# Down products of two expert layers on f32 operands, and one more block of rows summed by TensorE

### What is the reference?

```python
# layer 0: 8 routed experts (top 2) and 2 shared ones, SwiGLU, hidden size 768
g = einsum('th,eih->tei', x, gate_w); u = einsum('th,eih->tei', x, up_w)
y = einsum('tei,ehi->teh', silu(g) * u, down_w)
out = shared_sum / 2 + einsum('teh,te->th', y_routed, combine)   # combine: normalised top-2 scores

# layer 1: 8 routed experts (top 2), hidden size 768
for e in range(8):
    he = gelu(t @ w1[e].T + b1[e]); ye = he @ w2[e].T + b2[e]
    out = out + cw[:, e:e+1] * ye
return x + out
```

### What was edited?

The hidden rows are kept once, as f32 (`hid`), written by VectorE's product with the gate in the first layer and by ScalarE's Gelu in the second. The down products take them and the f32 weights directly, one instruction where there were three. The remainders of the down weights (`rest_down`, third part of `low`) and of the hidden rows are gone. In the second layer 4 blocks stay in SBUF in place of 3, three of them are summed ahead of the last down product, and the addition of the residual on GpSimd is moved behind the first one-hot rows. The router's `sel` and the operands of its counting products are bf16.

```diff
-    def low(self, po, w, down=(0, IC * D)):
+    def low(self, po, w):
         self.loaded(po, w)
         self.rest(po, w, slice(0, self.tail_at))
         self.rest(po, w, slice(self.tail_at, self.down_at)).then_inc(self.up_low, 1)
-        if down[1] > down[0]:
-            self.rest(po, w, slice(self.down_at + down[0], self.down_at + down[1])).then_inc(self.down_low, 1)
...
-        pe.matmul(y[0:TP, 0:NTILE, :], self.fixed("below"), sel[:, :, :], start=True, stop=False)
+        pe.matmul(y[0:TP, 0:NTILE, :], below, sel[:, :, :], start=True, stop=False)
...
-    LATE = 0 if plan.dense(plan.n_sets - 1) else 3
+    LATE = 0 if plan.dense(plan.n_sets - 1) else 4
     STORED = plan.n_blocks - LATE
...
-        hi = k.sb(ctx, tag + "hi", [128, NB, NP, 3 * CAP], BF16)
-        lo = k.sb(ctx, tag + "lo", [128, NB, NP, 3 * CAP], BF16)
+        hid = k.sb(ctx, tag + "hid", [128, NB, NP, 3 * CAP])
...
             def _(po):
-                if add_in:
-                    po.tensor_tensor(k.H[:, :], k.H[:, :], src[:, :], ALU.add).then_inc(added, 1)
                 po.wait_ge(norm.xt_ready, NTILE)
...
                 po.wait_ge(router.hot_ready, 2)
+                if add_in:
+                    po.tensor_tensor(k.H[:, :], k.H[:, :], src[:, :], ALU.add).then_inc(added, 1)
                 for w in range(low_from, plan.n_sets):
                     choose(w + AHEAD)
-                    after(po, lo_ready, plan.starts(w - 2) if w >= 3 else 0)
-                    eb.low(po, w, (0, IC * D) if w < FIRST_V else (0, down_split))
+                    after(po, h_ready, plan.starts(w - 2) if w >= 3 else 0)
+                    eb.low(po, w)
...
-                            pe.matmul(to, hi[:, r, part, t], dh, start=begin, stop=False)
-                            pe.matmul(to, hi[:, r, part, t], dl, start=False, stop=False)
-                            ins = pe.matmul(to, lo[:, r, part, t], dh, start=False, stop=end)
+                            ins = pe.matmul(to, hid[:, r, part, t], weight(c), start=begin, stop=end)
...
                     if LATE and n == NSTEP - 2:
-                        scatter(0)
-                for i in range(1, LATE):
+                        for i in range(LATE - 2):
+                            scatter(i)
+                for i in range(LATE - 2 if LATE else 0, LATE):
                     scatter(i)
...
-                                ins = act.activation(z, z, ACT.Gelu, bias=f[:, w % eb.slots, at:at + 1])
-                        ins.then_inc(hf_ready, 1)
+                                ins = act.activation(hid[:, n % NB, side, c], k.PS[:, a + side, c], ACT.Gelu, bias=f[:, w % eb.slots, at:at + 1])
+                        ins.then_inc(h_ready, 1)
...
                     if gated:
                         v.wait_ge(act_ready, n + 1)
-                        v.tensor_tensor(k.PS[:, b, 0:wide], sg[:, n % 2, 0:wide], k.PS[:, b, 0:wide], ALU.mult).then_inc(hf_ready, 1)
-                        if not plan.dense(w):
-                            rest_down(w + 1, s, 2)
-                    elif w > 0:
-                        rest_down(w + 1, 0, 1)
+                        after(v, down_mm, n - NB + 1)
+                        v.tensor_tensor(hid[:, n % NB, 0, 0:wide], sg[:, n % 2, 0:wide], k.PS[:, b, 0:wide], ALU.mult).then_inc(h_ready, 1)
                     if w > 0 and s == 0:
                         hots(w + 1)
-                    if w == 0 or not gated:
-                        routing(w, s)
-                    v.wait_ge(hi_ready, n + 1)
-                    after(v, down_mm, n - NB + 1)
-                    if gated:
-                        v.tensor_tensor(lo[:, n % NB, 0, 0:wide], k.PS[:, b, 0:wide], hi[:, n % NB, 0, 0:wide], ALU.subtract).then_inc(lo_ready, 1)
...
+                    routing(w, s)
```

More of the change, by code:

```diff
@@ L918, in __init__ @@
         self.up_low = nc_sem(k, tag + "up_low")
-        self.down_low = nc_sem(k, tag + "down_low")
         self.gate, self.gate_b = gate, gate_b
@@ L986, in __init__ @@
         self.first_routed = 0 if on_softmax else 1
-        self.lg, self.pr, self.key, self.cand, self.rank, self.sel, self.qs, self.place = (
-            k.sb(ctx, tag + n, [TP, NTILE, NE]) for n in ("lg", "pr", "key", "cand", "rank", "sel", "qs", "place"))
+        self.lg, self.pr, self.key, self.cand, self.rank, self.qs, self.place = (
+            k.sb(ctx, tag + n, [TP, NTILE, NE]) for n in ("lg", "pr", "key", "cand", "rank", "qs", "place"))
+        self.sel = k.sb(ctx, tag + "sel", [TP, NTILE, NE], BF16)
         self.oh = k.sb(ctx, tag + "oh", [TP, 2, NTILE, NE])
@@ L996, in __init__ @@
         self.qo = k.sb(ctx, tag + "qo", [TP, NTILE, NOVER])
-        self.late = k.sb(ctx, tag + "late", [TP, NTILE, 3])
+        self.late = k.sb(ctx, tag + "late", [TP, NTILE, NOVER - 1])
         self.more, self.blocks, self.ends, self.shift_by = (k.sb(ctx, tag + n, [128, NE]) for n in ("more", "blocks", "ends", "shift_by"))
@@ L1057, in counts @@
         y = k.PS[:, self.BANK, 0:(NTILE + 1) * NE].rearrange("p (t e) -> p t e", e=NE)
-        ones = self.fixed("ones")
+        ones, below = (self.fixed(name).bitcast(BF16)[:, 1::2] for name in ("ones", "below"))
         pe.wait_ge(k.routes.routes_in, 16)
         pe.wait_ge(self.sel_ready, 1)
-        pe.matmul(y[0:TP, 0:NTILE, :], self.fixed("below"), sel[:, :, :], start=True, stop=False)
+        pe.matmul(y[0:TP, 0:NTILE, :], below, sel[:, :, :], start=True, stop=False)
         pe.matmul(y[0:TP, 1:NTILE, :], ones[:, 0:TP], sel[:, 0:1, :].to_broadcast([TP, NTILE - 1, NE]), start=False, stop=False)
@@ L1244, in experts @@
 def experts(k, tag, cw, eb, on_softmax, src, spread, out=None, gain=None, gain_rows=None, add_in=False, b2=None,
-            column=None, low_from=2, keep_on_act=True, down_split=0,
+            column=None, low_from=2, keep_on_act=True,
             act_work=None, spare=()):
@@ L1259, in experts @@
     AHEAD = 2 if gated else 3
-    LATE = 0 if plan.dense(plan.n_sets - 1) else 3
+    LATE = 0 if plan.dense(plan.n_sets - 1) else 4
     STORED = plan.n_blocks - LATE
-    FIRST_V = low_from
     RETURN = STORED * CAP
@@ L1318, in experts @@
         xg_ready = k.sem(ctx, tag + "xg_ready")
-        down_low_v = k.sem(ctx, tag + "down_low_v")
         y_kept = k.sem(ctx, tag + "y_kept")
@@ L1324, in experts @@
         act_ready = k.sem(ctx, tag + "act_ready")
-        hf_ready = k.sem(ctx, tag + "hf_ready")
-        hi_ready = k.sem(ctx, tag + "hi_ready")
-        lo_ready = k.sem(ctx, tag + "lo_ready")
+        h_ready = k.sem(ctx, tag + "h_ready")
         down_mm = k.sem(ctx, tag + "down_mm")
@@ L1344, in after @@
                 e.wait_ge(sem, count)
[L1346 to L1353, removed]
         with nc.Block() as block:
@@ L1448, in first @@
                         pe.wait_ge(eb.up_low, w + 1)
-                    after(pe, lo_ready, n - 1)
+                    after(pe, h_ready, n - 1)
                     if plan.dense(w):
@@ L1480, in second @@
                     w, s = plan.steps[n]
-                    pe.wait_ge(lo_ready, n + 1)
-                    if s == 0:
-                        down_lows(pe, w)
+                    pe.wait_ge(h_ready, n + 1)
                     r = n % NB
@@ L1487, in weight @@
                         at = slice(eb.down_at + c * D, eb.down_at + (c + 1) * D)
-                        return eb.high(w, at), eb.rest_of(w, at)
+                        return eb.f[:, w % eb.slots, at]
                     if plan.dense(w):
@@ L1495, in second @@
                         for part, c in chunks:
-                            dh, dl = weight(c)
                             begin = s == 0 and part == 0
@@ L1501, in second @@
                                 t = slice(j * TP, (j + 1) * TP)
-                                pe.matmul(to, hi[:, r, part, t], dh, start=(begin and j != 1), stop=False)
-                                pe.matmul(to, hi[:, r, part, t], dl, start=False, stop=False)
-                                ins = pe.matmul(to, lo[:, r, part, t], dh, start=False, stop=(end and j != 0))
+                                ins = pe.matmul(to, hid[:, r, part, t], weight(c), start=(begin and j != 1), stop=(end and j != 0))
                                 if last:
@@ L1517, in second @@
                         for i in range(3):
-                            dh, dl = weight(3 * s + i if gated else 3 * part + i)
+                            c = 3 * s + i if gated else 3 * part + i
                             t = slice(i * CAP, (i + 1) * CAP)
@@ L1606, in _ @@
                     if gated:
-                        after(act, hf_ready, n - 1)
+                        after(act, h_ready, n - 1)
                         act.activation(sg[:, n % 2, 0:wide], k.PS[:, a, 0:wide], ACT.Silu).then_inc(act_ready, 1)
-                    elif plan.dense(w):
+                    else:
+                        after(act, down_mm, n - NB + 1)
                         for side in range(2):
```

(27 more changed lines are left out.)

### What does the profiler show before the change?

One profiled execution on the slowest core, in us unless ns is written; L12 is line 12 of the kernel. 1 busy time (PEld: TensorE's weight loads), 2 busy tenths in 40 slices (PEclk: granted clock), 3 DMA queues, 4 the chain that ended last, 5 costly groups with the idle time before them and its releaser, 6 DMA issues. The chain is left out here.

```text
span 469.8 us, 9898 instructions; the slowest of 8 cores (462.9 to 469.8 us)
## 1 busy us (share of the span) xinstructions
PE 390.5 (83%) x3785; PEld 308.1 (66%) x3785; DVE 343.1 (73%) x707; ACT 237.5 (51%) x529; POOL 198.1 (42%) x151
## 2 busy tenths in 40 slices
PE   1839998969769778986999999998999797889880
PEld 1727785659668667755665655697688386778780
DVE  2687855667997898744779999595774747997932
ACT  2666556334335445442697867552665526355630
POOL 3001813074668776150144233300293605896641
PEclk9959999997889999997999999999999669797996
DMA  7915999954647680013102000000895001562011
GB/s 173 241 35 163 310 333 329 325 213 163 237 166 267 220 307 21 19 42 106 47 6 64 1 0 3 0 1 0 293 325 214 1 1 60 178 238 76 27 34 49
DMA packets 15347, 62.10 MB, mean 132 GB/s; under 512 B 4327, under 2 KB 8828, under 8 KB 11076
## 3 DMA queue, kind: packets, MB, share of 16 engines
q1 hardware_dynamic: 12244, 45.39, 30.2%
q0 software_dynamic: 2784, 15.92, 10.1%
q10 hardware_dynamic: 272, 0.16, 0.1%
HBM read 58.95 MB, written 2.45 MB: 131 GB/s over the span
## 5 line engine op out<-in xcount | busy, mean ns | idle before, releaser
L961 POOL TENSOR_TENSOR ex_f<-ex_f 128x1536 bf16<-128x1536 f32 (+4 forms) x71 | 126.2, 1807 | 84.6 <-DVE ex_lo L1767 27.9
L961 DVE TENSOR_TENSOR ex_f<-ex_f 128x576 bf16<-128x576 f32 x35 | 55.0, 1571 | 0.0
L1625 ACT ACTIVATE ex_hi<-PS 128x384 bf16<-128x384 f32 (+1 forms) x38 | 18.5, 488 | 52.1 <-DVE PS L1755 52.1
L1435 PE MATMUL PS<-ex_rt_hot,ex_xr 124*128 124x128 bf16 x300 | 23.6, 235 | 25.2 <-DVE ex_rt_hot L1180 25.2
L1463 PE MATMUL PS<-ex_xg,ex_f 128*128 128x128 bf16 x228 | 43.5, 229 | 0.3 <-DVE ex_lo L1767 0.3
L1465 PE MATMUL PS<-ex_xg,ex_f 128*128 128x128 bf16 x228 | 43.5, 229 | 0.0
L1464 PE MATMUL PS<-ex_xg,ex_f 128*128 128x128 bf16 x228 | 43.4, 229 | 0.0
L1522 PE MATMUL PS<-ex_f,ex_hi 128*128 128x192 bf16 x150 | 39.2, 261 | 3.4 <-DVE H L1668 3.4
L1755 DVE TENSOR_TENSOR PS<-ex_sg,PS 128x384 f32<-128x384 f32 (+1 forms) x38 | 21.1, 554 | 25.8 <-ACT ex_sg L1608 25.8
L1435 PEld LDWEIGHTS PS<-ex_rt_hot,ex_xr 124*128 124x128 bf16 x300 | 20.1, 106 | 28.9 <-issue 28.6
L1523 PE MATMUL PS<-ex_f,ex_hi 128*128 128x192 bf16 x150 | 38.8, 259 | 0.0
(11 more groups left out here) (395 smaller groups left out, 1123.4 us busy)
## 6 DMA issues: line engine op xcount, KB each, us to landing
ex_f<-ex_w_dram SPq DMA_DIRECT2D x10, 1728.0 KB, 12.5
ex_f<-ex_w_dram SPq DMA_DIRECT2D x8, 1155.0 KB, 19.7
mm_wr<-mm_wr_dram SPq DMA_DIRECT2D x1, 2304.0 KB, 39.5
mm_wr<-emb_dram SPq DMA_DIRECT2D x6, 352.0 KB, 12.7
ex_returned<-ex_y SPq DMA_DIRECT2D x22, 96.0 KB, 2.8
mm_wi<-mm_wi_dram SPq DMA_DIRECT2D x2, 1024.0 KB, 44.6
mm_wo<-mm_wo_dram SPq DMA_DIRECT2D x1, 1728.0 KB, 44.5
mm_wg<-mm_wg_dram SPq DMA_DIRECT2D x2, 768.0 KB, 32.1
```

Source lines behind the costliest of these rows:

```text
L961: return e.tensor_tensor(self.rest_of(w, cols), self.f[:, w % self.slots, cols], self.high(w, cols), ALU.subtract)
L1435: ins = pe.matmul(k.PS[:, GATHER, q * CAP:(q + 1) * CAP], xr[:, t, q, :], router.hot[:, b % 2, t, :], start=(q == 0 and t == 0), stop=(q = ...
```

### What were the times without the change?

| | |
|---|---|
| median of 3 runs | 471.23 us (468.88 to 480.73) |
| profiled execution | 471.62 us, span of its slowest core 469.8 us |
| busy over the span | TensorE 390.5, VectorE 343.1, ScalarE 237.5, GpSimd 198.1 us |
| blocks of the first expert layer, 100 to 195 us | TensorE 76.7, VectorE 81.0, GpSimd 61.2 us of 95; granted clock 0.83 to 1.00 |
| blocks of the second, 390 to 450 us | TensorE 50.4, VectorE 52.3, GpSimd 41.6 us of 60; granted clock 0.77 to 1.00 |
| the end, 450 to 470 us | TensorE 6.6, VectorE 5.3, GpSimd 7.8 us of 20 |

### Faster or slower?

Change in run time: -8.2%.

The changed kernel takes 431.86 us (median of 4 runs, 431.76 to 452.48) against 470.83 us before; the ratio is 0.9185 with a 95% interval of 0.9156 to 0.9214. That is 39 us less, where 17 us were forecast. The highest run was a disturbed one, which the ratio leaves out. The spans of its cores are 426.1 to 429.8 us, their mean granted clocks 0.973 to 0.982 (before 462.9 to 469.8 us and 0.927 to 0.951).

A forecast was written before the change was run, and what follows sets the result against it. VectorE was taken as the fullest engine of the expert stages before, TensorE as the bound after. Gains of 9 us (layer 1), 3 us (layer 2) and 5 us (end) sum to 17 us, 471 to 454 us, range 444 to 463.

The forecast's parts named there:

- The main cause: Both expert stages: VectorE is the fullest engine, 81.0 of 95 us and 52.3 of 60 us, while TensorE has idle gaps.
- The new bound and its period: Expert blocks: TensorE becomes the bound; a block of layer 1 takes 6.4 us in place of 7.3.
- The price of f32 products: Down products on TensorE: 0.07 us more each, 8 us for 114 in layer 1, 6 us for 90 in layer 2.
- The step that failed: Expert stages: TensorE's idle time less added work; layer 1 18 less 8, 9 us reached; layer 2 9.6 less 6, 3 us.
- The second step that failed: Dense stage of layer 2: the forecast sum of 9, 3 and 5 us holds no term for it.
- The end: Return of stored rows through memory: with one stored block fewer it starts a block earlier, 5 us.
- The way to the other side: Both stages: TensorE already mostly the bound, f32 products cost 14 us, only 12 us come back, 473 us; no own chance given.

### Why was the prediction wrong, and what it had right?

The time fell from 470.8 to 431.9 us. 454 us with a range of 444 to 463 was forecast: the direction and the main mechanism (VectorE is relieved, TensorE becomes the bound) were right, the 17 us were less than half of the real 39, and two steps on the way to them failed.

- **The main cause.** VectorE was the bound of the expert blocks (busy 72.3 of 86.8 us in eleven blocks of the first layer, waits behind GpSimd included), and its work on the remainders of the down weights held up the one-hot rows for which TensorE waits. With that work left out alone (GpSimd's smaller share of it too), and the products still in bf16, the kernel took 445.9 us, 25.8 us of the gain; eleven blocks of the first layer, where only VectorE had that work, went from 86.8 to 71.5 us. With VectorE's part of it put back into the changed kernel, on data nobody reads, it took 444.3 us, 12.4 us more, and these blocks 77.3 to 78.7 us. TensorE's wait for the one-hot rows fell from 25.2 to 2.7 us with the change. The prediction named this bound, and it held.
- **The new bound and its period.** It said that TensorE becomes the bound and that a block of the first expert layer takes 6.4 us in place of 7.3. It takes 6.4 us in the mean of eleven (most take 6.25), and TensorE is busy 68.3 of the 70.2 us, 6.2 a block as forecast. Right.
- **The price of f32 products.** 0.33 us a product against 0.26 for three bf16 ones was forecast and is what the traces show (1.96 us for six; in eleven blocks of the first layer TensorE's busy time is 68.3 us with f32 products and 63.3 with bf16 ones at the same clock). Even so f32 products beat bf16 ones without weight remainders by 5 us (440.9 against 445.9 us). The hidden rows need no split: TensorE's wait of 2.4 us for it in the second layer's dense stage is gone, and that stage took 17.6 us in place of 23.0. That the split explains all of it was not shown.
- **The step that failed: the gain of a stage as TensorE's idle time less its new work.** The prediction took 18 us of idle less 8 us for the first layer, and 9.6 less 6 for the second, and so wrote 9 and 3 us. The blocks gave 16.6 us, and 12.1 on the slowest core (9.5 on most cores). Its own period would have given the first: eleven blocks took 86.8 us, and 11 x 6.4 is 70.4 us, against 70.2 measured. What was wrong is to charge the new work in full to a busy time measured at a lower clock. Before, TensorE was busy 68.8 of the 86.8 us at a mean granted clock of 0.92. The same number of bf16 products, in the kernel without weight remainders, took 63.3 us at a clock of 1.00, 5.5 us less; with f32 products it was 68.3 us, 5.0 us more. The two cancel, so nearly the whole idle time of 18.0 us came back (1.9 us of it is left). In the second layer's 9 blocks the slowest core was busy 44.9 of 54.5 us before and 42.4 of 42.4 us after. Moreover 8 us is the price of all 114 products of the first layer, of which 66 stand in these eleven blocks. Over the whole kernel TensorE's busy sum stayed at 389 to 391 us while the kernel, with slower products, became 40 us shorter.
- **The clock was a consequence.** When the gaps were filled with idle products and VectorE's work was left, the clock of the first layer's blocks rose from 0.92 to 1.00 and the time did not move (ratio 1.0007, 0.9976 to 1.0038; eleven blocks 86.6 us against 86.8, TensorE still idle for 8.3 of them). In the second layer's blocks it may have cost something: before, the two cores at a clock of 0.87 took 54.5 us where the six others took 51.9; which came first was not tried. That the clock counts once TensorE is the bound was not tried by itself. The Trainium skill, TensorE: Matmul & The Clock Gate, section "HAM oscillation — how this bites in real kernels", treats gaps in TensorE's work as a cost through the clock; the case agrees that in the block stages the lower clock went with the gaps (0.92 with them, 1.00 with them filled), but in the first layer's blocks, where VectorE was the bound, it cost no time.
- **The second step that failed: the dense stage of the second layer stood at nothing.** No term stood for it. The stretch that holds it went from 22.5 to 16.2 us. Two things shorten it, each alone by two thirds or more of what both give together: with f32 products alone it took 17.6 us; with bf16 products and all remainders, but four blocks kept in SBUF, the addition on GpSimd moved and the counts in bf16, it took 18.3 us. With three blocks kept in the changed kernel it took 14.9 us, so the fourth block does not bring this; the moved addition and the bf16 counts were not tried apart. TensorE's wait for the split hidden rows in this stage, 2.4 us with bf16 products and no weight remainders, is gone with f32 ones.
- **The end.** 5 us were forecast for one stored block fewer. The changed kernel with three blocks kept in SBUF in place of four took 436.8 us, 5.0 us more. The size came out, but only 3.7 us of it stand at the end (26.9 us from the last gather in place of 23.2); some 2 us stand where the code of the two kernels is the same, so the agreement is in part luck. The end is now TensorE's last products, not the return through memory.
- **The way to the other side** was that TensorE had been the bound in most of both stages, the f32 products cost their full 14 us and the kernel ends at 473 us. The 25.2 us of its waits for VectorE's one-hot rows spoke against it, and it is refuted by the 25.8 us that the kernel lost without the weight remainders, at the same number of products on TensorE.

### What carries over to other kernels?

Work out a stage's gain from the new bound's work per block at the clock it will have, times the number of blocks, and not from the idle time of that engine in the old trace: its busy time there can contain work at a lower clock that goes away with the gaps (68.8 us became 63.3 for the same products here). Give a term to every stage that the change touches, also to one that holds little of the work: 6 us of this gain came from such a stage. Three bf16 products for one f32 product save little on TensorE here (0.26 against 0.33 us at 192 columns), and the splits they need on other engines can cost more than that; add those up, with the waits behind them, before the split is made. Before filling gaps to raise the clock, see which engine sets the period.

### What was not expected of the hardware?

In these traces VectorE's operations whose two inputs lie in SBUF do not run beside GpSimd's products of weight remainders, they wait for the end of one that runs, or of both of a pair. The one-hot rows of 124x384 took 0.54 us free of it and 3.03 us when they started 1.57 us into GpSimd's 4.18 us pair (they ended at 153.01, GpSimd at 152.59); VectorE's weight operation of 128x576, put back into the changed kernel, took 0.81 and 3.22 us; in the kernel before the same size took 0.83 and 2.00 us. VectorE's products that read PSUM kept their 0.55 us inside the same GpSimd work. Of VectorE's 55 us for weight remainders before, 35 operations at 0.83 us make only 29; 14 of them took 0.80 to 0.83 us, and the other 21, all but one started inside a product of GpSimd, took 1.2 to 4.7. In a block of the first layer one of the two waited. The one-hot rows went on waiting: 25 of them took 30.7 us in both kernels. The Trainium skill, SBUF — State Buffer, section "🔬 SBUF: two separate sides", states that VectorE and GpSimd share a port pair as an exclusive lock held for the whole instruction; these durations agree.

The granted clock of a stage can rise from 0.92 to 1.00 with no effect on its time, as the idle products in TensorE's gaps showed.
